# Biases by ScalarE, keys by GpSimd, and a first stage shared by three engines in a decoder layer

**Trace summary.** The page is one execution under the profiler, slowest core; times in us unless marked ns, Lnnn a source line. Parts: engine busy times, 40 slices in busy tenths (PEclk is TensorE's granted clock), DMA queues, the critical chain, the costliest instruction groups (busy, mean ns, idle before and its releaser), DMA issues. The chain is left out here.

```text
span 1963.6 us, 27991 instructions
## 1 busy us (share of the span) xinstructions
PE 1814.6 (92%) x10149; PEld 1395.6 (71%) x10149; DVE 1352.3 (69%) x2422; ACT 948.0 (48%) x1786; POOL 821.1 (42%) x672
## 2 busy tenths in 40 slices
PE   4799997999999999996997699999999999999997
PEld 3677775555555555543664599999899999989996
DVE  6599964565655656543899796777677777767774
ACT  2322222555555555552444322666565566645653
POOL 8634457656666666531000122333343433333332
PEclk9899997999999999998998799999999999999998
DMA  5144546244433434304886723888888888988884
GB/s 190 43 135 158 176 160 197 61 97 90 97 78 83 97 89 100 80 27 140 282 286 217 237 43 81 234 269 252 235 271 260 262 260 254 280 226 246 271 256 86
DMA packets 170566, 338.99 MB, mean 173 GB/s; under 512 B 23510, under 2 KB 76377, under 8 KB 160796
## 3 DMA queue, kind: packets, MB, share of 16 engines
q1 hardware_dynamic: 144124, 279.39, 44.9%
q0 software_dynamic: 25600, 57.70, 14.3%
q10 hardware_dynamic: 704, 0.10, 0.0%
HBM read 239.62 MB, written 95.20 MB: 171 GB/s over the span
## 5 line engine op out<-in xcount | busy, mean ns | idle before, releaser
L838 DVE TENSOR_REDUCE c_mx<-c_unit 128x2 f32<-128x832 f32 x256 | 253.4, 1021 | 212.7 <-PE c_unit L997 212.1
L922 ACT ACTIVATE c_e<-c_ps 128x512 f32<-128x512 f32 x416 | 244.6, 602 | 240.6 <-PE c_ps L1011 213.4
L1604 DVE TENSOR_TENSOR f_w_low<-f_raw,f_w_high 128x704 fp32r<-128x704 f32 x256 | 223.7, 921 | 58.1 <-ACT f_w_high L1733 58.1
L807 POOL TENSOR_TENSOR c_es<-c_e 128x512 f32<-128x512 f32 x128 | 163.9, 1302 | 166.5 <-ACT c_e L922 166.5
L1571 POOL DMA_INDIRECT out<-f_y,f_row_at x64 | 124.6, 1947 | 242.7 <-DMA out<-f_y,f_row_at 125.9
L135 POOL DMA_INDIRECT ahead_rows<-kv_scratch,ahead_rowidx x208 | 197.7, 950 | 58.4 <-issue 54.9
L1733 ACT CAST f_w_high<-f_raw 128x704 fp32r<-128x704 f32 x256 | 185.4, 783 | 55.6 <-PE f_up L1809 55.6
L1556 POOL TENSOR_TENSOR f_xs_low<-f_xraw,f_xs_high 128x512 fp32r<-128x512 f32 x32 | 46.3, 1446 | 309.7 <-ACT f_xs_high L1725 293.6
L1753 ACT ACTIVATE f_silu<-f_up 128x352 f32<-128x352 f32 x128 | 59.4, 464 | 209.3 <-PE f_up L1809 209.3
L1809 PE MATMUL f_up<-f_sup_high,f_xs_high 128*128 128x352 f32 x512 | 130.4, 336 | 25.2 <-DVE f_sup_low L1594 15.2
L1609 DVE TENSOR_TENSOR f_w_low<-f_raw,f_w_high 128x512 fp32r<-128x512 f32 (+1 forms) x192 | 132.1, 708 | 22.5 <-ACT f_w_high L1741 22.5
(11 more groups left out here) (235 smaller groups left out, 4551.4 us busy)
## 6 DMA issues: line engine op xcount, KB each, us to landing
f_raw<-w SPq DMA_DIRECT2D x64, 1408.0 KB, 6.7
f_raw<-w SPq DMA_DIRECT2D x64, 512.0 KB, 7.4
kv_scratch<-b_kvrow SPq DMA_DIRECT2D x32, 512.0 KB, 3.2
f_raw<-w SPq DMA_DIRECT2D x64, 192.0 KB, 8.6
qh_scratch<-b_qh SPq DMA_DIRECT2D x32, 256.0 KB, 2.3
ql_scratch<-b_ql SPq DMA_DIRECT2D x32, 256.0 KB, 2.3
ahead_q<-qh_scratch SPq DMA_DIRECT2D x32, 256.0 KB, 5.3
c_q<-qh_scratch SPq DMA_DIRECT2D x32, 256.0 KB, 5.4
```

What stands on the lines that cost most here:

```text
L807: nc.gpsimd.tensor_tensor(es[:, u, j], e[:, u, j], e[:, u, 4 + j], ALU.add).then_inc(added, 1)
L838: nc.vector.tensor_reduce(mx[:, h, 2 * m:2 * m + 2, j], unit_of("scores", g, h, p)[:, :, 0:SLOTS], AX_X, ALU.max).then_inc(s1_read, 1)
L922: nc.scalar.activation(e[:, tt % 2, n], ps[at % 2][:], ACT.Exp, scale=SCALE).then_inc(exp_done, 1)
L1604: nc.vector.tensor_tensor(w13[1][:, at], raw13[:, r % 2, k], w13[0][:, at].bitcast(F32), ALU.subtract).then_inc(w13_low, 1)
```

**Old kernel.**

| what | us |
| --- | --- |
| median of three runs | 1957.4 (1957.08 to 1961.32) |
| the profiled execution's own time | 1965.51 |
| its span | 1963.6 |
| TensorE busy, whole span | 1814.6 (92%) |
| VectorE busy | 1352.3 (69%) |
| ScalarE busy | 948.0 (48%) |
| GpSimd busy | 821.1 (42%) |
| GpSimd busy from 20 to 70 us | 50.0 of 50 |
| TensorE busy from 160 to 200 us | 40.0 of 40 |
| VectorE busy from 160 to 200 us | 38.9 of 40 |
| ScalarE busy from 160 to 200 us | 11.8 of 40 |
| GpSimd busy from 160 to 200 us | 20.3 of 40 |

**Reference program.**

```python
h = layernorm(x)                                   # over 512 features
q = (h @ Wq + bq)  # 16 heads of 32
k = (h @ Wk + bk)  # 8 heads of 32
v = (h @ Wv + bv)  # 8 heads of 32
q = q * cos + rotate_half(q) * sin
k = k * cos + rotate_half(k) * sin
routing = sigmoid(h @ Wr + br).transpose(0, 2, 1)
_, idx = top_k(routing, 409)                       # per batch and head
```

**Modification.** In the first stage ScalarE normalises the row groups 0 to 2 of each block, as `rs * x + offset` with `offset = -mean * rs` made by VectorE, and GpSimd normalises group 3. GpSimd also makes the low parts of the projection's weights. The logits have one buffer instead of two. In the projection there are no bias products: the biases lie broadcast over all partitions in `wide`, ScalarE copies them into the banks ahead of the products, and the products add to them. ScalarE copies k and v out of the bank together into `kvrow`, and GpSimd multiplies the keys by the tables from there; VectorE multiplies only q. The loads of q for the next stage and two copies into `kt` are spread over more tiles.

```diff
@@ normalise_and_route @@
+    BY_SCALAR = 3
@@ normalise_and_route, GpSimd @@
-                for j in range(4):
+                for j in range(BY_SCALAR, 4):
...
+                if 3 <= n < 3 + KD:
+                    qkv.take_low(pool, nc.gpsimd, n - 3)
@@ normalise_and_route, ScalarE @@
+            def normalise(n):
+                act.wait_ge(offset_set, n + 1)
+                for j in range(BY_SCALAR):
+                    rows = x[n % SLOTS][:, j]
+                    nc.scalar.activation(rows, rows, ACT.Identity, bias=offset[:, n % SLOTS, j:j + 1], scale=rs[:, n % SLOTS, j:j + 1]).then_inc(normed, 1)
@@ project_and_rank, VectorE @@
-                dve.wait_ge(kv_projected, n + 1)
-                for part, to in enumerate((qkc, qks)):
-                    nc.vector.tensor_tensor(heads(to[:, u, D:QK]), heads(pkv[u][:, 0:D // 2]), table(part, KV_HEADS), ALU.mult).then_inc(k_multiplied, 1)
@@ project_and_rank, ScalarE @@
-            def copy_v(n):
+            def fill_q(n):
+                if n < 2:
+                    act.wait_ge(opened, 4)
+                else:
+                    act.wait_ge(q_multiplied, 2 * n - 2)
+                nc.scalar.copy(pq[n % 2][:], wide[:, 0:D]).then_inc(q_filled, 1)
+
+            def fill_kv(n):
+                if n >= 2:
+                    act.wait_ge(kv_copied, n - 1)
+                nc.scalar.copy(pkv[n % 2][:], wide[:, D:]).then_inc(kv_filled, 1)
+
+            def copy_kv(n):
                 u = n % 2
-                act.wait_ge(k_multiplied, 2 * n + 2)
+                act.wait_ge(kv_projected, n + 1)
                 if n >= 2:
                     act.wait_ge(kv_stored[u], 16 * (n // 2))
-                nc.scalar.copy(kvrow[:, u, :, 3 * DH:], heads(pkv[u][:, D // 2:])).then_inc(v_copied, 1)
+                nc.scalar.copy(kvrow[:, u, :, 2 * DH:].rearrange("p h (a c) -> p h a c", c=DH), pkv[u][:].rearrange("p (a h c) -> p h a c", a=2, c=DH)).then_inc(kv_copied, 1)
...
             for n in range(TILES):
                 if n >= 2:
                     high_q(n - 2)
+                if 2 <= n + 1 < TILES:
+                    fill_q(n + 1)
+                    fill_kv(n + 1)
                 if n:
                     high_k(n - 1)
                 if n >= 2:
                     low_q(n - 2)
-                copy_v(n)
+                copy_kv(n)
@@ project_and_rank, GpSimd @@
+            def multiply_k(n):
+                u, j = n % 2, n % (S // P)
+                pool.wait_ge(kv_copied, n + 1)
+                if n >= 2:
+                    pool.wait_ge(k_rotated, 2 * n - 2)
+                for part, to in enumerate((qkc, qks)):
+                    nc.gpsimd.tensor_tensor(heads(to[:, u, D:QK]), kvrow[:, u, :, 2 * DH:3 * DH], cs[:, j, part:part + 1, :].broadcast_to([P, KV_HEADS, DH]), ALU.mult).then_inc(k_multiplied, 1)
...
             for n in range(TILES):
-                rotate(n)
+                rotate_q(n)
                 if n:
                     low_k(n - 1)
+                multiply_k(n)
+                rotate_k(n)
@@ project_and_rank, TensorE @@
-                nc.tensor.matmul(out[:], ones[:], bias3[:, cols], start=True, stop=False)
```

More of the change, by code:

```diff
@@ L49, in open, with open_bias, load, load_bias @@
     def open(self, region, name, sem):
+        self.raw = region(f"{name}_raw", [P, KD, self.columns])
+        self.raw_in, self.high_done, self.low_done = sem(f"{name}_raw_in"), sem(f"{name}_high_done"), sem(f"{name}_low_done")
+    def open_bias(self, region, name, sem):
         each = self.columns // P
-        self.raw = region(f"{name}_raw", [P, KD, self.columns])
         self.whole = region(f"{name}_whole", [P, each])
         self.part = region(f"{name}_part", [P, 3, each], BF16)
-        self.raw_in, self.whole_in, self.zeroed = sem(f"{name}_raw_in"), sem(f"{name}_whole_in"), sem(f"{name}_zeroed")
+        self.whole_in, self.zeroed = sem(f"{name}_whole_in"), sem(f"{name}_zeroed")
         self.step, self.rows_out, self.rows_in = sem(f"{name}_step"), sem(f"{name}_rows_out"), sem(f"{name}_rows_in")
[L57 to L62, removed]
+    def load(self, sp, weights):
+        at = 0
+        for weight in weights:
             n = weight.shape[1]
             sp.dma_start(self.raw[:, :, at:at + n], weight.rearrange("(k p) n -> p k n", p=P)).then_inc(self.raw_in, 16)
-            sp.dma_start(self.whole[at // each:(at + n) // each, :], bias.rearrange("(p c) -> p c", c=each)).then_inc(self.whole_in, 16)
             at += n
         self.loads = len(weights)
+    def load_bias(self, sp, bias):
+        sp.dma_start(self.whole[:], bias.rearrange("(p c) -> p c", p=P)).then_inc(self.whole_in, 16)
     def take_high(self, act, k):
@@ L73, in take_high, with take_low @@
         self.nc.scalar.copy(self.high[:, k], self.raw[:, k]).then_inc(self.high_done, 1)
[L75 to L78 removed]
+    def take_low(self, waiter, engine, k):
+        waiter.wait_ge(self.high_done, k + 1)
+        engine.tensor_tensor(self.low[:, k], self.raw[:, k], self.high[:, k].bitcast(F32), ALU.subtract).then_inc(self.low_done, 1)
     def zero(self, engine):
@@ L125, in __init__, with load_q @@
         self.kv_stored = [sem(f"kv_stored{u}") for u in range(2)]
-    def load_q(self, sp, t, tile, q_in, g, h):
-        for part, name in enumerate(("qh", "ql", "qh")):
+    def load_q(self, sp, t, tile, q_in, g, h, parts=range(3)):
+        for part in parts:
+            name = ("qh", "ql", "qh")[part]
             source = t[name].rearrange("b g (j d) s -> (b g) d j s", d=DH)
@@ L144, in __init__, with normalise_and_route @@
         self.high, self.low = zip(*parts)
-def normalise_and_route(nc, t, qkv, ahead, xt, cs, region, over_sixth, over_seventh):
+def normalise_and_route(nc, t, qkv, ahead, xt, cs, wide, region, over_sixth, over_seventh):
     BLOCKS, SLOTS, BANKS = Transposed.BLOCKS, 4, 6
+    BY_SCALAR = 3
     with ExitStack() as ctx:
@@ L165, in normalise_and_route @@
         rs = region("a_rs", [P, SLOTS, 4])
+        offset = region("a_offset", [P, SLOTS, 4])
         eps = region("a_eps", [P, 1])
@@ L171, in normalise_and_route @@
         logits = [ctx.enter_context(nc.psum_tensor(f"a_logits{u}", [P, HALF], F32)) for u in range(2)]
-        ident_in, wr_zeroed, wr_in, br_in, cs_in = (sem(f"a_{n}") for n in ("ident_in", "wr_zeroed", "wr_in", "br_in", "cs_in"))
+        ident_in, wr_zeroed, wr_in, br_in, cs_in, wide_in = (sem(f"a_{n}") for n in ("ident_in", "wr_zeroed", "wr_in", "br_in", "cs_in", "wide_in"))
         first_in = [sem(f"a_first_in{j}") for j in range(4)]
@@ L201, in _ @@
                     sp.dma_start(cs[:], t["cs"].rearrange("j p a c -> p j a c")).then_inc(cs_in, 16)
-                    qkv.store_rows(sp)
-                if n == SLOTS:
-                    qkv.place_rows(sp)
+                    at = 0
+                    for bias in (t["bq"], t["bk"], t["bv"]):
+                        sp.dma_start(wide[:, at:at + bias.shape[0]], bias.rearrange("(o n) -> o n", o=1).broadcast_to([P, bias.shape[0]])).then_inc(wide_in, 16)
+                        at += bias.shape[0]
                 sp.wait_ge(logits_out, n + 1)
-                sp.dma_start(t["lg"][n // 2, :, n % 2 * HALF:(n % 2 + 1) * HALF], lg[:, n % 2]).then_inc(ahead.lg_stored, 16)
-            sp.wait_ge(qkv.rows_in, 16)
+                sp.dma_start(t["lg"][n // 2, :, n % 2 * HALF:(n % 2 + 1) * HALF], lg[:]).then_inc(ahead.lg_stored, 16)
+            sp.wait_ge(wide_in, 48)
             sp.wait_ge(cs_in, 16)
@@ L211, in _, with normalise_last @@
         def _(pool):
-            def normalise(n):
+            def normalise_last(n):
                 pool.wait_ge(inverted, n + 1)
-                for j in range(4):
+                for j in range(BY_SCALAR, 4):
                     rows = x[n % SLOTS][:, j]
-                    nc.gpsimd.tensor_scalar(rows, rows, mv[:, n % SLOTS, j, 0:1], rs[:, n % SLOTS, j:j + 1], ALU.subtract, ALU.mult).then_inc(normed, 1)
+                    nc.gpsimd.tensor_scalar(rows, rows, mv[:, n % SLOTS, j, 0:1], rs[:, n % SLOTS, j:j + 1], ALU.subtract, ALU.mult).then_inc(last_normed, 1)
             nc.gpsimd.memset(wr[:], 0.0).then_inc(wr_zeroed, 1)
-            qkv.zero(nc.gpsimd)
             for n in range(BLOCKS):
-                normalise(n)
+                normalise_last(n)
+                if 3 <= n < 3 + KD:
+                    qkv.take_low(pool, nc.gpsimd, n - 3)
         @block.vector
@@ L227, in take_stats @@
                 if n >= SLOTS:
-                    dve.wait_ge(normed, 4 * (n - SLOTS + 1))
+                    dve.wait_ge(normed, BY_SCALAR * (n - SLOTS + 1))
+                    dve.wait_ge(last_normed, n - SLOTS + 1)
                 for j in range(4):
@@ L242, in invert @@
                 nc.vector.reciprocal(rs[:, n % SLOTS], sd[:, n % SLOTS]).then_inc(inverted, 1)
+                dve.wait_ge(inverted, n + 1)
```

(106 more changed lines are left out.)

24 lines of the change are left out of this document (13 added, 11 removed).

**Outcome.** Slower: a run takes 1.2% more time than it did.

The changed kernel takes 1980.0 us (1979.07 to 1987.86, four runs), the one before 1958.9 us; the ratio is 1.0116, 95% interval 1.0087 to 1.0145. It is slower by 21 us.

A forecast was written before the change was run, and what follows sets the result against it. The prediction took a loop of waits through the two-halved kv row buffer to set the projection's tile, leaving TensorE partly idle. Sum: 1957.4 - 15 + 60, and a little for the clock: 2003 us, range 1982 to 2026.

The forecast's parts named there:

- the 60 us for the projection: Projection stage: two us more than now in about 30 tiles, a loss of 60 us.
- The 15 us for the first stage: First stage: three of four normalisations go from GpSimd to ScalarE, making the stage shorter by about 15 us.
- The loop: Projection: copy_kv, GpSimd's key products and sums, high_k, low_q, ql and kv stores, next copy_kv; a loop through kvrow's two halves.
- The loop's length: Projection: 0.6 + 1.5 + 0.8 + 0.6 + 0.6 + 4.4 + 0.2 for hand-overs = 8.7 us.
- the 4.4 us from the end of low_q to the copy: Projection: the loop's part through the kv store, read from low_q at 288.13 and the copy at 293.09.
- The tile before: Projection of the kernel before: a tile takes 6.65 us, from 291.36 to 298.01, with TensorE full.
- What TensorE needs: Projection after the change: TensorE needs about 6.2 us a tile and becomes idle a quarter of the time.
- the case that the loop fits into TensorE's time: Strongest other side: kv store lands sooner, both stages gain, kernel near 1928 us; chance of faster by over 0.2%: 0.07.
- The "little for the clock": Projection: a lowered clock while TensorE is partly idle could add a little more; no separate size given.
- The first stage: First stage: GpSimd sets the pace at 8.5 us a block; after the change an estimated 6.5 us a block.
- The extent of the two stages: The change acts in the first two stages, taken as the first 302 us of the span.

**Why the prediction was right in direction and wrong in size.**

The main cause of the measured outcome, 1980.0 us in place of 1958.9: the key products were given to GpSimd behind ScalarE's copy into the two-halved `kvrow`. That put them into a loop of waits, which now takes 7.9 us a tile in place of 6.4, longer than the work of any engine in most tiles, and the projection stage went from 233.2 to 269.1 us. Storing `kvrow` ahead of the q rows, nothing else, opened the loop and brought the kernel from 1980.0 to 1930.7 us. Putting low_q (ScalarE's write of q's remainder) ahead of high_k (its write of the high part of k) brought 1946.9 us. Putting the key products back on VectorE brought 1945.4 us and a projection stage of 231.6 us.

The step that failed is the 60 us for the projection, which measured 35.9: the loop was put at 8.7 us, and it was 7.9 to 8.1, and the tile before at 6.65, and it was 7.02 in the mean. The 15 us for the first stage measured 11.4.

- **The loop: right but for one sentence.** The prediction named its links (copy, key products, key sums, high_k, low_q, kv store, next copy) and said that it would set the tile. The trace shows them in that order, and three edits at different places each removed the loss. That sentence is on the kernel before: that nothing ahead of low_q waited for the last copy. ScalarE runs its instructions in order, so low_q waited behind the copy there too: copy at 204.26, low_q at 206.39, next copy at 210.68, a turn of 6.42 us. The change did not make a loop, it put 1.46 us more between the copy and low_q (3.59 us in place of 2.13).
- **The loop's length: too long.** It was put at 8.7 us; a turn measured 7.88 us, and 8.07 us was the mean distance of the copies. The largest error, 0.7 us, is the 4.4 us from the end of low_q to the copy, read at one late tile where gathers ran beside it. In the plain tiles of both kernels it is 4.29 us from low_q's start, so 3.71 us from its end. Beyond it, instructions in a row on ScalarE start 0.5 us apart, where 0.6 was counted.
- **The tile before: too short.** It was taken as 6.65 us from one late pair of products. The mean over 31 tiles was 7.02 us: two tiles of 10.8 and 9.1 us came behind the burst of six q loads on the queue (in the first the wait for the kv store was 8.7 us), and the first four took 7.4 in the mean. The change spreads those loads, and no tile of that length is left behind them: the longest there is 8.15 us. The loss a tile was thus 8.07 - 7.02 = 1.05 us, not 2.05: 32.6 us over 31 tiles in place of 60.
- **What TensorE needs: right at about 6.2 us a tile, and right that the saving would not show.** TensorE was busy 120.4 of 140 us after, 139.1 before, so it was idle for 14%, not a quarter. With the kv store put ahead of the q rows it was busy all the time at 6.15 us a tile, and the 1930.7 us of that kernel are near the 1928 that the prediction gave for the case that the loop fits into TensorE's time. The "little for the clock" did not show: the granted clock in that stretch was 0.98 after and 1.00 before, and in the kernel with GpSimd's low parts of the weights one block later it was 1.00 and the projection took 269.5 us all the same.
- **GpSimd's larger load: not priced.** In the last tiles GpSimd also issues three gathers a tile. With the kv store ahead of the q rows, which removes the loop, three of them still took 8.0 to 8.4 us in place of 6.15, with ScalarE waiting up to 6.0 us for GpSimd. That is a second limit right under the loop, some 6 us in all.
- **ScalarE's fills of the banks with the biases: rightly left out of the loop.** With fills of one column in place of 512, which leaves out the biases, the kernel took 1984.5 us.
- **The first stage: mechanism right, gain 11.4 us for 15.** A block was put at 6.5 us. It measured 6.3 where nothing clashed, but 8.4 in the last four of eight, in which VectorE's offset stood behind GpSimd's low part of the weights. With these made one block later the stage ended 8.1 us earlier still, and the kernel took 1975.3 us. That clash was not seen in advance. ScalarE's normalisations were 0.80 us each, not 0.6, and three in a row took 2.2 us, within the 6.3 us block.
- **The extent of the two stages: misread.** They end at about 319 us in the kernel before, not at 302. No term of the sum rests on it.

**What to carry to other kernels.**

Where work is moved to an idle engine, first follow what the buffer it now reads from waits for: with two halves, one turn through copy, arithmetic, in-order queues and store has to be shorter than the tile's work, and the order of two instructions or of two stores decided it here (33 and 49 us). Look for the turn in the kernel before as well: here it already took 6.4 us from copy to copy. Price the new loop against the mean tile over the whole stage, bursts included, and read each leg where the traffic is that of most tiles. If all engines have idle time, look for a loop, and check a named releaser against the semaphore's own tile.

**What the runs showed of the hardware.**

VectorE's offset of 128x4, with two inputs in SBUF, takes 0.16 us, and 2.3 us when GpSimd's tensor_tensor of 128x1024, also with two inputs, is under way: it ends when that ends. Moving GpSimd's instruction alone took it back to 0.16 us.

The Trainium skill, page "SBUF — State Buffer", section "Who interferes with whom", says that a VectorE instruction with two SBUF inputs contends with a GpSimd instruction that reads SBUF, that the pair of ports they share is an exclusive lock, and that the order of issue decides who blocks. The four offsets agree. The kernel before bounds the rule: there VectorE's two-input low part of the weights, 128x1024, took 1.19 to 1.46 us while GpSimd's tensor_scalar instructions of 2.1 us ran back to back. The first of them:

```profile
52.56 2.06 POOL L216 TENSOR_SCALAR a_x<-a_x,a_mv,a_rs 128x512 f32<-128x512 f32 x1
...
54.32 1.19 DVE L78 TENSOR_TENSOR qkv_low<-a_qkv_raw,qkv_high 128x1024 fp32r<-128x1024 f32 x1
...
54.62 2.84 POOL L216 TENSOR_SCALAR a_x<-a_x,a_mv,a_rs 128x512 f32<-128x512 f32 x1
```

VectorE started 0.30 us before GpSimd's instruction was over and did not wait for its end. In the fourth case 1.69 us were left, and VectorE took 1.46 us in all. For this pair, with GpSimd first, the measurement decides: no full block. With VectorE first the page's rule fits: the GpSimd instruction that starts at 54.62, under VectorE's, takes 2.84 us in place of 2.07. In the other two cases of this kind it took 2.68 and 2.26 us, and all three ended 1.95 us after VectorE's instruction.

The next copy started 3.2 us after the issue of the 512 KB kv store in the plain tiles of three kernels: before, changed, and with low_q ahead of high_k. It is no constant of the whole stage: in the kernel before it was 3.9 us at one tile beside gathers (289.20 to 293.09) and 8.2 us behind the six loads of q (235.44 to 243.67). A loop through such a store has to be priced with the value of most tiles, and the bursts added to it.
